# Routing of the first batches in parts; eight experts take half of the tokens, then the other half

**Trace summary.** One profiled execution on the slowest core, in us unless ns is written; L12 is line 12 of the kernel. 1 busy time (PEld: TensorE's weight loads), 2 busy tenths in 40 slices (PEclk: granted clock), 3 DMA queues, 4 the chain that ended last, 5 costly groups with the idle time before them and its releaser, 6 DMA issues.

```text
span 503.4 us, 8046 instructions
## 1 busy us (share of the span) xinstructions
PE 434.7 (86%) x2908; PEld 300.7 (60%) x2908; DVE 380.7 (76%) x460; ACT 319.2 (63%) x481; POOL 168.7 (34%) x267
## 2 busy tenths in 40 slices
PE   4328799899998999999898685699999999999994
PEld 2104465565555555656565454478777777777783
DVE  6278776867777776788772463849999999999985
ACT  2404676667776776767677265447777777777772
POOL 6311254426465263650413234202233322222200
PEclk9655999999999999999999598789999999999999
DMA  7696334534444362331200050042323232433202
GB/s 249 192 249 149 105 83 115 165 81 136 107 114 128 85 177 65 103 99 37 69 0 3 4 169 0 18 156 83 106 104 106 104 105 104 151 137 131 85 1 86
DMA packets 34472, 52.37 MB, mean 104 GB/s; under 512 B 9104, under 2 KB 20768, under 8 KB 32704
## 3 DMA queue, kind: packets, MB, share of 16 engines
q1 hardware_dynamic: 33040, 51.04, 33.2%
q10 hardware_dynamic: 1392, 0.80, 0.6%
HBM read 41.20 MB, written 11.40 MB: 104 GB/s over the span
## 4 chain that ended last, share of the span: by engine, by line
DVE 45%; PE 41%; issue 7%; ACT 3%; POOL 2%; DMA 1%; DVEq 1%; ACTq 0%; POOLq 0%
DVE k_pad L895 14%; DVE maxes L728 13%; DVE probs L891 9%; PE banks L1055 9%; PE banks L1069 8%; PE banks L1039 5%; PE banks L1150 4%; PE banks L977 2%; PE banks L970 2%; PE banks L1011 1%; PE banks L1137 1%; PE banks L1139 1%; PE banks L1138 1%; PE banks L989 1%; PE banks L966 1%
## 5 line engine op out<-in xcount | busy, mean ns | idle before, releaser
L565 ACT ACTIVATE probs<-banks 128x512 f32<-128x512 f32 x256 | 137.7, 598 | 66.8 <-PE banks L1055 65.8
L728 DVE TENSOR_REDUCE maxes<-banks 128x4 f32<-128x2048 f32 x64 | 146.3, 2286 | 23.2 <-PE banks L1039 23.1
L1055 PE MATMUL banks<-q_shift,k_pad 128*128 128x256 f32 x512 | 100.4, 319 | 6.2 <-DVE logits L771 6.1
L1150 PE MATMUL banks<-k_pad,w_hi 128*128 128x512 f32 x256 | 93.7, 408 | 9.8 <-DVE k_pad L895 9.0
L891 DVE TENSOR_TENSOR probs<-probs,v_one 128x1024 f32<-128x1024 f32 x64 | 81.2, 1269 | 18.0 <-ACT probs L635 8.1
L1055 PEld LDWEIGHTS banks<-q_shift,k_pad 128*128 128x128 f32 x512 | 72.5, 195 | 36.1 <-issue 17.9
L895 DVE TENSOR_TENSOR k_pad<-probs,k_pad 128x1024 fp32r<-128x1024 f32 x63 | 89.3, 1418 | 0.8 <-ACT k_pad L641 0.7
L635 ACT ACTIVATE probs<-banks,b 128x1024 f32<-128x1024 f32 x64 | 71.6, 1118 | 28.1 <-PE banks L1139 28.1
L641 ACT ACTIVATE k_pad<-probs 128x1024 fp32r<-128x1024 f32 x64 | 67.9, 1061 | 25.6 <-PE banks L1150 21.2
L1069 PE MATMUL banks<-probs,v_one 128*32 128x256 f32 x1024 | 70.2, 393 | 0.0
L1150 PEld LDWEIGHTS banks<-k_pad,w_hi 128*128 128x128 f32 x256 | 48.8, 190 | 26.8 <-DVE k_pad L895 14.3
(11 more groups left out here) (126 smaller groups left out, 412.9 us busy)
## 6 DMA issues: line engine op xcount, KB each, us to landing
v_one<-expert_weights SPq DMA_DIRECT2D x12, 1024.0 KB, 4.7
k_pad<-k_rows SPq DMA_DIRECT2D x128, 64.0 KB, 2.0
k_rows<-k_hi SPq DMA_DIRECT2D x16, 256.0 KB, 3.1
q_stack<-q_rows SPq DMA_DIRECT2D x32, 128.0 KB, 2.8
w_raw<-in_experts SPq DMA_DIRECT2D x16, 256.0 KB, 4.8
v_one<-expert_weights SPq DMA_DIRECT2D x8, 512.0 KB, 5.1
ctx_t<-in_ctx_t SPq DMA_DIRECT2D x8, 256.0 KB, 2.9
k_rows<-k_lo SPq DMA_DIRECT2D x8, 256.0 KB, 3.0
```

What stands on the lines that cost most here:

```text
L565: act.activation(probs[:, kt:kt + 2, i, :], bank_of("unit", u).rearrange("p (k q) -> p k q", k=2), ACT.Exp, scale=SCALE).then_inc(exp_done, 1)
L728: dve.tensor_reduce(maxes[:, b % 2, qt, g, :], sc, AX_X, ALU.max).then_inc(max_done, 1)
L1055: last = pe.matmul(bank[:, s * NQ:(s + 1) * NQ], k_pad[u // 8 % KBUFS][:, i, (kt + s) * P:(kt + s + 1) * P], q_shift[:, u // 16 % 2, g % 2 ...
L1150: last = pe.matmul(out, wt[:, n, w], gt[:, k % 2, g], start=False, stop=True, skip_group_check=True)
```

**Starting point.**

- median of 3 runs: 504.19 us
- the profiled execution's own time: 505.53 us
- its span in the trace: 503.4 us, mean granted TensorE clock 0.945
- TensorE busy: 434.7 us (86%)
- VectorE busy: 380.7 us (76%)
- ScalarE busy: 319.2 us (63%)
- GpSimd busy: 168.7 us (34%)
- chain that ended last: VectorE 45%, TensorE 41%, issue 7%, ScalarE 3%, GpSimd 2%

**Task.**

```python
x = x + tanh(g_xattn) * mha(layernorm(x), ctx, ctx, mask, ...)
h = layernorm(x)
probs = softmax(h @ router_w + router_b)          # (tokens, 16)
topw, topi = top_k(probs, 4)
c = one_hot(topi) weighted by topw / sum(topw)    # (tokens, 16)
for e in range(16):                               # w1: 128x256, w2: 256x128
    acc += (gelu(h @ w1[e] + b1[e]) @ w2[e] + b2[e]) * c[:, e]
x = x + tanh(g_ffn) * acc
```

**Modification.** The routing of the first four batches (`router(0, part)`) is cut into six parts and placed in batch 6, a batch earlier; its weights are transposed five steps of the list earlier in batch 7. The experts go by turns of two units: eight experts, not four, take the first half of the tokens, then the same eight the second half, then the other eight experts take both halves. The weights of four of the first eight experts lie in key buffers that attention has left (`spare`). Routing weights come by half, into four buffers. The second routing is placed in parts between units 8 and 12. TensorE's list puts `hidden(v + AHEAD)` ahead of `output(v)`, and AHEAD goes from 3 to 2. GpSimd no longer takes the low half of unit 3. The core of the diff:

```diff
-UNITS_E = MT * 2
-EARLY_E = 4
-FIRST = [(e, 2 * half + mt) for half in range(2) for e in range(EARLY_E) for mt in range(MT)]
-POOL_UNIT = 3
-AHEAD = 3
-WBUFS = 4
+EARLY_E = 8
+TURNS = [(e, half) for half in range(2) for e in range(EARLY_E)] + [(e, half) for e in range(EARLY_E, NEXP) for half in range(2)]
+UNITS_E = len(TURNS) * MT
+AHEAD = 2
+WBUFS, WSLOTS = 4, 8
+CWBUFS = 4
+PARTS = 6
...
+        spare = [k_pad[s][:, :, :].rearrange("p (a i) n -> p a (i n)", a=4) for s in (4, 0)]
+        halves = [(w_hi[:, n, :], w_lo[:, n, :]) for n in range(WBUFS)] + [(a[:, n, :], a[:, n + 1, :]) for a in spare for n in (0, 2)]
...
-        cw = [under[:, n * TOK:(n + 1) * TOK] for n in (0, 1)]
-        cw_first = [under[:, n * HALF:(n + 1) * HALF] for n in range(EARLY_E)]
+        cw = [under[:, n * HALF:(n + 1) * HALF] for n in range(CWBUFS)]
...
+            def weights_to_rows(half):
+
+                sp.wait_ge(cwt_ok, 2 * half + 2)
+                sp.dma_start(t["cw"][:, half * HALF:(half + 1) * HALF], cw_t[:, half * HALF:(half + 1) * HALF]).then_inc(st_cw, 16)
+
+            def expert_weights(n):
+                e, half = TURNS[n]
+                if n < CWBUFS:
+                    sp.wait_ge(pv_done, (B - 1 + n // 2) * 16)
+                else:
+                    sp.wait_ge(gw_ok, (n - CWBUFS + 1) * MT)
+                sp.wait_ge(st_cw, 16 * half + 16)
+                sp.dma_start(cw[n % CWBUFS], t["cw"][e:e + 1, half * HALF:(half + 1) * HALF].partition_broadcast(P)).then_inc(
+                    ld_cw[n % CWBUFS], 16)
+
+            weights_to_rows(0)
+            for n in range(EARLY_E):
+                expert_weights(n)
+                if n in (CWBUFS, CWBUFS + 1):
+                    weights(n + 2)
+            weights_to_rows(1)
+            for n in range(EARLY_E, len(TURNS)):
+                expert_weights(n)
+                if n < WSLOTS + 2:
+                    weights(n)
+                elif WSLOTS + 2 <= n - 3 < NEXP:
+                    weights(n - 3)
...
             def weight_halves(e):
                 pool.wait_ge(ld_exp[e % 2], 16 * (e // 2 + 1))
-                if e >= WBUFS:
-                    pool.wait_ge(ff_done, last_unit(e - WBUFS))
-                pool.tensor_scalar(w_hi[:, e % WBUFS, :], w_raw[:, e % 2, :], 1.0, 0.0, ALU.mult, ALU.add).then_inc(w_hi_ok, 1)
+                high, low = halves[e % WSLOTS]
...
-                if b == B - 1 and kk == 6:
+                if b == B - 2 and kk == 1:
                     router_exp(0)
...
-            first_gelu(0)
+            gelu(0)
             attn_t_copy(B - 1)
-            first_gelu(1)
-            hi_half(0)
-            first_gelu(2)
-            hi_half(1)
-            first_gelu(3)
-            x1_t_copy(B - 1)
-            hi_half(2)
-            router_exp(1)
-            for v in range(4, len(FIRST)):
-                first_gelu(v)
+            for v in range(1, UNITS_E):
+                gelu(v)
+                if v == 7:
+                    x1_t_copy(B - 1)
                 hi_half(v - 1)
-            for v in range(len(FIRST), NEXP * UNITS_E):
-                gelu(v, v % UNITS_E, v // UNITS_E)
-                hi_half(v - 1)
-            hi_half(NEXP * UNITS_E - 1)
+                if v == 9:
+                    router_exp(1)
+            hi_half(UNITS_E - 1)
...
-            def router(half, meanwhile=lambda: None, midway=lambda: None):
+            def router(half, part):
...
+                if part == 0:
+                    dve.wait_ge(lg_ok, (half + 1) * B // 2)
+                    step(dve.tensor_reduce(low, logits[:, tiles, :], AX_X, ALU.max))
+                    dve.tensor_tensor(z, logits[:, tiles, :], bc(low), ALU.subtract).then_inc(z_ok, 1)
+                elif part == 1:
+                    dve.wait_ge(rexp_ok, half + 1)
+                    step(dve.tensor_reduce(total, ez, AX_X, ALU.add))
+                    step(dve.reciprocal(total, total))
...
-                if b == B - 1 and kk == 5:
-                    router(0)
-            weights_out(0, [banks[:, 2, :], banks[:, 3, :]])
-
-            def weigh(v, k, weights):
+                if b == B - 2 and kk != 1 and kk < PARTS + 1:
+                    router(0, max(kk - 1, 0))
+                if b == B - 1 and kk == 6:
+                    weights_out(0, [banks[:, 2, :], banks[:, 3, :]])
+
+            def weigh(v):
+                dve.wait_ge(ld_cw[v // MT % CWBUFS], 16 * (v // MT // CWBUFS + 1))
                 dve.wait_ge(gelu_ok, v + 1)
                 if v >= 2:
                     dve.wait_ge(g_hi_ok, v - 1)
                     dve.wait_ge(g_lo_ok, v - 1)
-                dve.tensor_tensor(gw[k % 2], gel[k % 2], weights, ALU.mult).then_inc(gw_ok, 1)
+                dve.tensor_tensor(gw[v % 2], gel[v % 2], cw[v // MT % CWBUFS], ALU.mult).then_inc(gw_ok, 1)
 
             def lo_half(v):
                 dve.wait_ge(g_hi_ok, v + 1)
                 dve.tensor_tensor(g_lo[:, v % 2, :], gw[v % 2], g_hi[:, v % 2, :].bitcast(F32), ALU.subtract).then_inc(g_lo_ok, 1)
 
-            def first_weigh(v):
-                e, k = FIRST[v]
-                dve.wait_ge(ld_first[e], 16 + 16 * (k // 2))
-                weigh(v, k, cw_first[e])
-
             logits_out(B - 2)
             normalise(B - 1, 0)
             normalise(B - 1, 1)
-            first_weigh(0)
+            weigh(0)
             residual(B - 1)
             for step in range(4):
                 x1_statistics(B - 1, step)
-            lo_half(0)
-            first_weigh(1)
-            first_weigh(2)
-            lo_half(1)
-            first_weigh(3)
-            logits_out(B - 1)
-            router(1, lambda: lo_half(2), lambda: first_weigh(4))
-            weights_out(1, acc[2:4])
-            dve.wait_ge(g_lo_ok, POOL_UNIT + 1)
-            for v in range(5, len(FIRST)):
-                first_weigh(v)
+            for v in range(1, UNITS_E):
+                weigh(v)
                 lo_half(v - 1)
-            for v in range(len(FIRST), NEXP * UNITS_E):
-                e, k = v // UNITS_E, v % UNITS_E
-                if k == 0:
-                    dve.wait_ge(ld_cw[e % 2], 16 * ((e - EARLY_E) // 2 + 1))
-                weigh(v, k, cw[e % 2][:, (k // 2) * HALF:(k // 2 + 1) * HALF])
-                lo_half(v - 1)
-            lo_half(NEXP * UNITS_E - 1)
+                if v == 8:
+                    logits_out(B - 1)
+                    router(1, 0)
+                if v in (10, 11):
+                    router(1, 2 * v - 19)
+                    router(1, 2 * v - 18)
+                if v == 12:
+                    router(1, 5)
+                    weights_out(1, acc[2:4])
+            lo_half(UNITS_E - 1)
...
-                pe.wait_ge(max_done, B * BLOCKS)
-                transpose_weights(0, [banks[:, 2, :], banks[:, 3, :]])
+                    if k == B * BLOCKS - 3:
+                        pe.wait_ge(max_done, B * BLOCKS)
+                        transpose_weights(0, [banks[:, 2, :], banks[:, 3, :]])
...
-            def hidden(v, k, e):
-                mt, half = k % 2, k // 2
-                n = e % WBUFS
+            def hidden(v):
+                (e, half), mt = TURNS[v // MT], v % MT
+                high, low = halves[e % WSLOTS]
                 pe.wait_ge(w_lo_ok, e + 1)
                 wait(pe, gelu_ok, v - 1)
                 w = slice(mt * P, (mt + 1) * P)
                 for c in range(2):
...
             def experts():
 
                 last_n = B * G - 1
                 pe.wait_ge(hlo_ok, B // 2)
-                hidden(*unit(0))
+                pe.wait_ge(cwt_ok, 2)
+                hidden(0)
                 values(last_n, 2)
                 values(last_n, 3)
-                pe.wait_ge(cwt_ok, 2)
                 pe.wait_ge(exp_done, B * UNITS)
                 pe.wait_ge(x1t_ok, B - 1)
                 route(B - 2, bank_of("logits", B - 2))
                 transpose_heads(B - 1, 0, bank_of("heads_t0", B - 1))
                 transpose_heads(B - 1, 1, bank_of("heads_t1", B - 1))
-                hidden(*unit(1))
+                hidden(1)
                 transpose_attn(B - 1, bank_of("attn_t", B - 1))
                 pe.wait_ge(lg_ok, B - 1)
                 sum_b2(0)
                 project_o(B - 1, bank_of("wo", B - 1))
-                hidden(*unit(2))
-                output(*unit(0))
-                hidden(*unit(3))
-                output(*unit(1))
-                transpose_x1(B - 1, bank_of("x1_t", B - 1))
-                hidden(*unit(4))
-                pe.wait_ge(x1_ok, B)
-                route(B - 1, bank_of("logits", B - 1))
-                output(*unit(2))
-                hidden(*unit(5))
-                output(*unit(3))
-                hidden(*unit(6))
-                transpose_weights(1, acc[2:4])
-                output(*unit(4))
-                hidden(*unit(7))
-                output(*unit(5))
-                sum_b2(1)
-                pe.wait_ge(hlo_ok, B)
-                hidden(*unit(8))
```

(152 more changed lines are left out.)

**Forecast.** It took TensorE to bound the experts before, at 2.79 us per unit, and a two-unit loop after, at 3.4 us. 504 - 19 (gain) + 39 (loss) = 524 us, 8 times in 10 between 506 and 543.

**After the run.** The kernel now needs 4.6% more time.

The changed kernel takes 527.93 us (median of four runs, 526.16 to 530.2), against 504.5 us before (503.98 to 505.36): a ratio of 1.0465, 95% interval 1.0424 to 1.0505. The profiled execution took 526.16 us, with a span of 524.2 us.

What follows compares the result with a forecast made beforehand.

Steps and rivals of the forecast that it cites:

- The main cause: In the experts, AHEAD falling from 3 to 2 makes a 6.8 us loop carry two units, 3.4 us per unit.
- round trip: In the experts: output and hidden product 3.09 us, gelu 1.12, weighing 1.23, low half 1.22, hand-overs about 0.15; 6.8 us.
- The loss: In the experts, AHEAD 2 was to cost 0.61 us per unit over 64 units, 39 us.
- The gain: Way into the experts: first output product some 5 us earlier and about 14 us of stalls gone, 19 us.
- Its first part: Way into the experts: first output product some 5 us earlier than 298.79 us, as first routing leaves the last batch.
- about 14 of 20 us of stalls: In the experts, 64 units at 2.79 us end at 477 us, not near 497; about 14 us of that should go.
- bound by TensorE: Experts before the change: 86 matmuls in 20 us at clock 1.00, 2.79 us per unit of 12.
- risk that TensorE's gaps would lower its clock: In the experts, new TensorE gaps might lower its clock, as after attention; time above 524 us, no size or chance given.

**Why the prediction was right in its time, and wrong in two of its terms.**

**The main cause, as forecast.** TensorE's list computes hidden products ahead of output products, and the change cut that lead from three units to two. The hidden product of unit v+3 then stands behind the output product of unit v, which waits for v's low half (the remainder that VectorE computes). In VectorE's list that low half stands behind the weighing of unit v+1, which waits for that unit's gelu. So the round trip (gelu, weighing, low half, output and hidden product) leads from one gelu to the gelu two units later. It was forecast at 6.8 us for two units, 3.4 us per unit; the trace shows 6.72 us and 3.36. The forecast counted two units without naming VectorE's order; by TensorE's list alone it would be three units, 2.2 us each, and no loss. With the lead put back to three and all else as changed, the kernel took 498.89 instead of 527.93 us: the lead costs 29 us. The lead of two alone, in the kernel before, gave 549.94 instead of 504.93 us. And with half of gelu left out the changed kernel took 515.29 us, 12.6 us less, on an engine that idled half the time, which fits a round trip and no full engine.

**The loss was sized at 39 us and is 29.** The step that failed multiplied 0.61 us, the round trip's 3.4 us less TensorE's 2.79 us per unit, by all 64 units. The traces of the changed kernel with the lead at two and at three (executions of 526.16 and 500.16 us, 26 us apart) show where it holds: in the last 27 units, 3.35 against 2.75 us, 0.60 us each. The first 16 units take 66.7 and 60.6 us, a difference of 6.1 us, 0.38 us each, since other waits pace a part of them; units 16 to 63 differ by 20.0 us, 0.43 each, because the new order with a lead of three runs there at 2.94, not 2.79 us.

**The gain was sized at 19 us and is 6.** Its first part was right: the first output product starts 4.4 us earlier (5 forecast), although attention falls behind by 3.05 us while the routing runs in batch 6 (the residual addition in the next batch at 273.31 instead of 270.26 us). The step that failed expected about 14 of 20 us of stalls to go: with the lead at three, the first 16 units still take 60.6 us where 16 x 2.79 is 44.6, so 16.0 us of stalls are left of 21.9 before. One part was shown: with the second routing's choice of experts left out, 3.7 us went. The other stalls there were read in the trace, not tried: in the changed kernel with the lead at three VectorE waits 3.98 us, until 312.27 us, for a high half on ScalarE, in whose list a copy of the last batch stands ahead of it that waits for GpSimd's normalisation; 2.39 us, until 323.27 us, for a gelu behind two table loads of 1.28 us each around the router's exponential; and 2.51 us, until 337.81 us, for the transposed weights.

**A cost that the forecast did not have.** The forecast called the experts before the change bound by TensorE, at 2.79 us per unit. VectorE was as full there: between 400 and 417 us it waits for nothing, and its weighings start 2.49, 2.50, 2.49 and 3.79 us apart from 403.18 us on, 11.27 us for four units, 2.82 us each. The long step is the one in which GpSimd splits an expert's weights into a high and a low half; VectorE's low half beside it takes 2.31 instead of 1.22 us. In the kernel before:

```profile
408.17 1.23 DVE L891 TENSOR_TENSOR probs<-probs,v_one 128x1024 f32<-128x1024 f32 x1
410.66 1.42 DVE L891 TENSOR_TENSOR probs<-probs,v_one 128x1024 f32<-128x1024 f32 x1
412.00 2.31 DVE L895 TENSOR_TENSOR k_pad<-probs,k_pad 128x1024 fp32r<-128x1024 f32 x1
414.45 1.23 DVE L891 TENSOR_TENSOR probs<-probs,v_one 128x1024 f32<-128x1024 f32 x1
```

In the new order the first eight experts finish one after the other, every second unit, so GpSimd splits the next eight experts' weights every 6.3 us instead of every 11.3 us. VectorE alone then needs 2.49 + 3.79 = 6.28 us for two units, 3.14 us each, which with the lead at three is what units 20 to 36 take. So units 16 to 63 take 138.2 us with that lead instead of 131.5 before, and 6.7 us of the earlier start are given back. When the splits were shortened, units 20 to 36 fell from 3.14 to 2.79 us each, 5.6 us in all, and that kernel took 495.04 instead of 498.89 us. With the lead at two the splits cost little, since they fall mostly into VectorE's wait for gelu: units 20 to 36 take 3.40 us each and the later ones, without splits, 3.35.

The Trainium skill, page "SBUF — State Buffer", section "Who interferes with whom", says that a VectorE instruction with two SBUF inputs contends with a GpSimd instruction that reads SBUF, and calls what they share an exclusive lock, which the one that issues first holds. The trace agrees, in the changed kernel with the lead at three: a split issued at 368.48 us, during a weighing that ended at 369.47, ended at 370.61 us, 1.14 us after it, and the low half issued at 369.39 us ended at 371.70, 1.09 us after the split's end, near its own 1.22 us.

**Why the sum held.** 504 - 19 + 39 = 524 us was forecast; measured were -6 and +29, 527.93 us. The two misses, 13 and 10 us, nearly cancel, so the closeness of the time is luck: it confirms neither term. The round trip is confirmed by the trace and by the lead put back. The forecast's risk that TensorE's gaps would lower its clock did not come: the granted clock stayed at 1.00, 2.4 GHz, from 360 to 500 us, though TensorE was busy only 35.84 of 40 us from 440 to 480 us. With the lead of two in the kernel before it read 0.95 in 440 to 480 us, busy 31.84 of 40.

The Trainium skill, page "Perfetto Trace Analysis", section "Optimization Strategy", says that the same gap repeating on the engine that should be full can mean that no space is left for the next tile. Here it is not that: the same two pairs of PSUM banks serve a lead of three without the gap.

**What to carry to other kernels.**

Where one engine's list interleaves the first and the last step of a pipeline, add up the round trip over the other engines, read from every engine's list by how many units one trip advances, divide by that number, and compare it with the fullest engine's time per unit. Here that was 3.36 us against 2.79 us of the fullest engine: every engine showed idle time, a lead longer by one unit was worth 29 us, and halving gelu 12.6 us. Change that lead by itself and measure it before pricing a reordering around it. A reordering that finishes things in bursts also bunches the work that waits for them: look at which engine the burst shares, and whether that engine, too, was full before.

**What the runs showed of the hardware that was not expected.**

A GpSimd subtraction over 512 columns took 2.13 us beside VectorE's two-input work and 1.29 us where it began in VectorE's idle time (the changed kernel, at 366.65 us), while VectorE's took 2.31 instead of 1.22 us: both lose. With 8 columns instead of 512 the GpSimd instruction beside VectorE still took 1.05 us, which reads as waiting and not as work: it issued at 365.39 us during a low half that ended at 366.38, and ended at 366.44 us, 0.06 us later. The same is seen in the last batch's normalisation, whose twelve small GpSimd steps take 0.19 to 0.22 us each, 3.3 us together, in the batch before. Beside the first units of the kernel with the lead at three, each takes 1.0 to 1.3 us, 14.7 us together, and each ends 0.04 to 0.08 us after a weighing or a low half. One step in either place, with the low half beside the second:

```profile
275.40 0.19 POOL L441 TENSOR_TENSOR rstd<-rstd 128x2 f32<-128x2 f32 x1
293.13 1.22 DVE L900 TENSOR_TENSOR k_pad<-probs,k_pad 128x1024 fp32r<-128x1024 f32 x1
293.34 1.06 POOL L441 TENSOR_TENSOR rstd<-rstd 128x2 f32<-128x2 f32 x1
```

The next two lines are from the changed kernel, where the split fell into VectorE's wait for gelu:

```profile
366.65 1.29 POOL L469 TENSOR_TENSOR w_lo<-w_raw,w_hi 128x512 fp32r<-128x512 f32 x1
367.63 1.40 DVE L896 TENSOR_TENSOR probs<-probs,v_one 128x1024 f32<-128x1024 f32 x1 [1.54 <-ACT probs L643]
```
